# ScalarE centers half the nodes and VectorE scales them all, in the opening of a graph layer on one core

## What was changed

For slices 0 and 1 of x, ScalarE adds the negated mean into `h_sb` and then squares the slice in one instruction; before, it squared x with the mean as bias, tile by tile, and later computed relu(rstd * x + shift) tile by tile. VectorE now scales all four slices; `shift` is gone. VectorE's order changes: the sum of slice 0 comes before `take_rows`, all means and subtractions come before the first `count_below`, and the variance of slice 0 just before it. `rest_of_h` and `rest_of_rest` each stand one batch earlier, and ScalarE's `take_part` calls move ahead accordingly.

```diff
--- before.py
+++ after.py
@@ -168,7 +168,6 @@
         ident_b = sb("ident_b", [P, P], bf16)
 
         mean = sb("mean", [P, NT])
-        shift = sb("shift", [P, NT])
         var = sb("var", [P, NT])
         std = sb("std", [P, NT])
         rstd = sb("rstd", [P, NT])
@@ -228,10 +227,9 @@
         const_made, pool_step, dve_step = sem("const_made"), sem("pool_step"), sem("dve_step")
         comb_made, comb_out = sem("comb_made"), sem("comb_out")
         first_made, rows_found, rows_made_idx = sem("first_made"), sem("rows_found"), sem("rows_made_idx")
-        mean_made, mean_sub, squared, var_made, std_made, scale_made = (
-            sem("mean_made"), sem("mean_sub"), sem("squared"), sem("var_made"), sem("std_made"), sem("scale_made"))
-        h_made, h_scaled, h_out, part_made, rest_made = (
-            sem("h_made"), sem("h_scaled"), sem("h_out"), sem("part_made"), sem("rest_made"))
+        mean_made, centered, mean_sub, squared, var_made, std_made = (
+            sem("mean_made"), sem("centered"), sem("mean_sub"), sem("squared"), sem("var_made"), sem("std_made"))
+        h_made, h_out, part_made, rest_made = sem("h_made"), sem("h_out"), sem("part_made"), sem("rest_made")
         rest_in_parts = sem("rest_in_parts")
         bias_added = sem("bias_added")
         rows_in = [sem("rows_in0"), sem("rows_in1")]
@@ -339,8 +337,7 @@
                                          dst[PER:E].rearrange("(p e) -> p e", e=PER)[:, 0:1]).then_inc(next_in, 16)
                         sp.dma_start(dst_sb[ROWP - 1:ROWP, PER:PER + 1],
                                      dst[E - 1:E].rearrange("(p e) -> p e", e=1)).then_inc(next_in, 16)
-                        sp.wait_ge(h_made, SLICES - ACT_SLICES)
-                        sp.wait_ge(h_scaled, ACT_SLICES)
+                        sp.wait_ge(h_made, SLICES)
                         sp.dma_start(h_dram.rearrange("(t p) f -> p t f", p=P), h_sb[:, :, :]).then_inc(h_out, 16)
                     if j >= 2:
                         store_rows(j - 2)
@@ -358,14 +355,16 @@
                 for rows in row_groups:
                     act.dma_start(comb_dram[0:E, :].rearrange("(p e) w -> p (e w)", p=ROWP)[rows, :],
                                   comb_sb[rows, :].bitcast(i32)).then_inc(comb_out, 16)
-                for s in range(ACT_SLICES):
-                    act.wait_ge(mean_made, s + 1)
-                    for t in range(CUTS[s], CUTS[s + 1]):
-                        last = nc.scalar.activation(sq_sb[:, t, :], x_sb[:, t, :], ACT.Square, bias=mean[:, t:t + 1])
-                    last.then_inc(squared, 1)
-                for s in range(ACT_SLICES, SLICES):
+                for s in range(SLICES):
                     at = slice(CUTS[s], CUTS[s + 1])
-                    act.wait_ge(mean_sub, s - ACT_SLICES + 1)
+                    if s < ACT_SLICES:
+                        act.wait_ge(mean_made, s + 1)
+                        for t in range(CUTS[s], CUTS[s + 1]):
+                            last = nc.scalar.activation(h_sb[:, t, :], x_sb[:, t, :], ACT.Identity, bias=mean[:, t:t + 1])
+                        last.then_inc(centered, 1)
+                        act.wait_ge(centered, s + 1)
+                    else:
+                        act.wait_ge(mean_sub, s - ACT_SLICES + 1)
                     nc.scalar.activation(sq_sb[:, at, :], h_sb[:, at, :], ACT.Square).then_inc(squared, 1)
 
                 def root():
@@ -373,18 +372,9 @@
                     nc.scalar.activation(std[:, :], var[:, :], ACT.Sqrt, bias=eps_col[:, 0:1],
                                          scale=1.0 / F).then_inc(std_made, 1)
 
-                def scale():
-                    act.wait_ge(scale_made, 1)
-                    for s in range(ACT_SLICES):
-                        for t in range(CUTS[s], CUTS[s + 1]):
-                            last = nc.scalar.activation(h_sb[:, t, :], x_sb[:, t, :], ACT.Relu,
-                                                        bias=shift[:, t:t + 1], scale=rstd[:, t:t + 1])
-                        last.then_inc(h_scaled, 1)
-
                 def take_part(part):
                     if part == 0:
-                        act.wait_ge(h_made, SLICES - ACT_SLICES)
-                        act.wait_ge(h_scaled, ACT_SLICES)
+                        act.wait_ge(h_made, SLICES)
                         nc.scalar.copy(h_parts[:, :, 0, :], tops(h_sb)).then_inc(part_made, 1)
                     else:
                         act.wait_ge(rest_made, 1)
@@ -435,7 +425,7 @@
 
                 root()
                 take_codes(0)
-                scale()
+                take_part(0)
                 for j in range(DTS + 1):
                     f = j - 2
                     if f >= 0:
@@ -450,8 +440,6 @@
                         if u == 2 and f >= 0:
                             relu(f)
                         if j == 0 and u == 2:
-                            take_part(0)
-                        if j == 0 and u == 5:
                             take_part(1)
                         if u == 8:
                             take_rel(j)
@@ -553,8 +541,8 @@
 
                 def add_bias(f):
                     tiles = slice(2 * f, 2 * f + tiles_in(f))
+                    pool.wait_ge(centered, ACT_SLICES)
                     pool.wait_ge(mean_sub, SLICES - ACT_SLICES)
-                    pool.wait_ge(h_scaled, ACT_SLICES)
                     pool.wait_ge(w_in, 80)
                     nc.gpsimd.tensor_tensor(x_sb[:, tiles, :], x_sb[:, tiles, :],
                                             bc(b2_all[:, :].rearrange("p (o f) -> p o f", o=1), [P, tiles_in(f), F]),
@@ -595,15 +583,19 @@
                     count = CUTS[s + 1] - CUTS[s]
                     return bc(ap[:, CUTS[s]:CUTS[s + 1]].rearrange("p (t o) -> p t o", o=1), [P, count, F])
 
-                def find_mean(s):
+                def sum_features(s):
                     at = slice(CUTS[s], CUTS[s + 1])
                     dve.wait_ge(x_in[s], 16 * x_slice_dmas(s))
                     chain(nc.vector.tensor_reduce(mean[:, at], x_sb[:, at, :], AX.X, ALU.add))
+
+                def negative_mean(s):
+                    at = slice(CUTS[s], CUTS[s + 1])
                     return nc.vector.tensor_scalar(mean[:, at], mean[:, at], -1.0 / F, None, ALU.mult)
 
                 def subtract_mean(s):
                     at = slice(CUTS[s], CUTS[s + 1])
-                    chain(find_mean(s))
+                    sum_features(s)
+                    chain(negative_mean(s))
                     nc.vector.tensor_tensor(h_sb[:, at, :], x_sb[:, at, :], per_node(mean, s),
                                             ALU.add).then_inc(mean_sub, 1)
 
@@ -615,9 +607,7 @@
                 def normalize():
                     dve.wait_ge(std_made, 1)
                     chain(nc.vector.reciprocal(rstd[:, :], std[:, :]))
-                    by_act = slice(0, CUTS[ACT_SLICES])
-                    nc.vector.tensor_tensor(shift[:, by_act], mean[:, by_act], rstd[:, by_act], ALU.mult).then_inc(scale_made, 1)
-                    for s in range(ACT_SLICES, SLICES):
+                    for s in range(SLICES):
                         part = h_sb[:, CUTS[s]:CUTS[s + 1], :]
                         nc.vector.scalar_tensor_tensor(out=part, in0=part, scalar=0.0, in1=per_node(rstd, s),
                                                        op0=ALU.max, op1=ALU.mult).then_inc(h_made, 1)
@@ -669,8 +659,7 @@
                     nc.vector.tensor_reduce(cnt[j % 2][:, 0:n], below[j % 2][:, 0:n, :], AX.X, ALU.add).then_inc(cnt_made, 1)
 
                 def rest_of_h():
-                    dve.wait_ge(h_made, SLICES - ACT_SLICES)
-                    dve.wait_ge(h_scaled, ACT_SLICES)
+                    dve.wait_ge(h_made, SLICES)
                     nc.vector.tensor_tensor(rest_sb, h_sb[:, :, :], tops(h_sb), ALU.subtract).then_inc(rest_made, 1)
 
                 def rest_of_rest():
@@ -778,15 +767,17 @@
                 nc.vector.memset(eps_col[:, :], EPS)
                 find_rows()
                 pack_src()
+                sum_features(0)
                 take_rows()
-                for s in range(ACT_SLICES):
-                    find_mean(s).then_inc(mean_made, 1)
-                for s in range(ACT_SLICES, SLICES - 1):
+                negative_mean(0).then_inc(mean_made, 1)
+                sum_features(1)
+                negative_mean(1).then_inc(mean_made, 1)
+                for s in range(ACT_SLICES, SLICES):
                     subtract_mean(s)
+                variance(0)
                 count_below(0)
                 set_pointers(0)
-                subtract_mean(SLICES - 1)
-                for s in range(SLICES):
+                for s in range(1, SLICES):
                     variance(s)
                 count_below(1)
                 set_pointers(1)
@@ -796,9 +787,9 @@
                 for j in range(DTS):
                     for b in range(batches_of(j)):
```

(4 more changed lines are left out.)

## The program it belongs to

```python
def reference(x, src, dst, edge_attr_64, W1, b1, W2, b2):
    h = jnp.maximum(_layernorm(x, axis=-1), 0.0)
    msg = h[src] + edge_attr_64
    agg = jax.ops.segment_sum(msg, dst, num_segments=x.shape[0])
    return x + jax.nn.relu(agg @ W1 + b1) @ W2 + b2
```

## Where the time went without the edit

| | |
|---|---|
| time, median of 3 runs | 523.41 us (523.13 to 524.75) |
| the profiled execution | 523.8 us, span 522.0 us |
| PE busy | 464.7 us (89%) |
| DVE busy | 433.5 us (83%) |
| ACT busy | 385.8 us (74%) |
| POOL busy | 341.6 us (65%) |

### Profiler output for the unedited kernel

One profiled execution on the slowest core, in us unless ns is written; L12 is line 12 of the kernel. 1 busy time (PEld: TensorE's weight loads), 2 busy tenths in 40 slices (PEclk: granted clock), 3 DMA queues, 4 the chain that ended last, 5 costly groups with the idle time before them and its releaser, 6 DMA issues.

```text
span 522.0 us, 28262 instructions
## 1 busy us (share of the span) xinstructions
PE 464.7 (89%) x12541; PEld 408.7 (78%) x12541; DVE 433.5 (83%) x527; ACT 385.8 (74%) x525; POOL 341.6 (65%) x226
## 2 busy tenths in 40 slices
PE   1013799999999999999999999999999999999994
PEld 1003687888888888889888988888888888898884
DVE  4689986889988988898898889889889888969650
ACT  2579874877877787788787878778787877887820
POOL 5487998567696696678669668766966875215300
PEclk9999997999999999999999999999999999999998
DMA  9667037745554645655565565455546555545300
GB/s 199 193 193 213 8 103 185 200 125 156 150 140 137 188 118 156 155 148 137 139 178 131 140 166 138 138 155 155 153 121 173 141 145 159 141 126 131 99 1 12
DMA packets 142767, 73.70 MB, mean 141 GB/s; under 512 B 26780, under 2 KB 140686, under 8 KB 142518
## 3 DMA queue, kind: packets, MB, share of 16 engines
q1 hardware_dynamic: 139241, 65.32, 47.0%
q0 software_dynamic: 3168, 4.90, 3.8%
q10 hardware_dynamic: 234, 1.65, 0.9%
HBM read 66.98 MB, written 4.86 MB: 138 GB/s over the span
## 4 chain that ended last, share of the span: by engine, by line
PE 85%; DVE 4%; POOL 3%; DMA 3%; ACT 2%; issue 1%; SPq 0%; DVEq 0%
PE sum_ps L883 25%; PE sum_ps L905 21%; PE count_ps L870 18%; PE sum_ps L891 13%; POOL ell L539 3%; PE sum_ps L920 3%; PE sum_ps L927 3%; ACT h_sb L380 2%; DMA g<-in_dst,row_i 1%; PE sum_ps L855 1%; DMA dst_sb<-in_dst 1%; DMA ell<-comb_rows,ell_idx 1%; DVE counts L637 1%; DVE var L613 1%; DVE counts L674 1%
## 5 line engine op out<-in xcount | busy, mean ns | idle before, releaser
L432 ACT CAST counts<-count_ps 128x882 bf16<-128x882 f32 (+2 forms) x369 | 327.3, 973 | 59.9 <-PE count_ps L870 57.8
L712 DVE TENSOR_TENSOR lo_hot<-lo_table,codes 128x3328 bf16<-128x3328 bf16 (+3 forms) x123 | 232.9, 1894 | 42.8 <-PE count_ps L870 37.2
L539 POOL DMA_INDIRECT ell<-comb_rows,ell_idx x50 | 132.6, 2651 | 100.5 <-DVE ell_idx L684 71.3
L883 PE MATMUL sum_ps<-counts,h_parts 128*128 128x256 bf16 (+1 forms) x1225 | 145.3, 272 | 0.0
L870 PE MATMUL count_ps<-hi_hot,lo_hot 64*128 64x49 bf16 x6256 | 115.3, 184 | 21.6 <-DVE hi_hot L712 10.1
L870 PEld LDWEIGHTS count_ps<-hi_hot,lo_hot 64*128 64x128 bf16 x6256 | 98.1, 94 | 44.9 <-issue 28.2
L883 PEld LDWEIGHTS sum_ps<-counts,h_parts 128*128 128x128 bf16 x1225 | 114.3, 98 | 18.3 <-issue 0.2
L905 PE MATMUL sum_ps<-e_hot,edges 128*64 128x24 f32 x3528 | 114.1, 218 | 0.2 <-issue 0.2
L905 PEld LDWEIGHTS sum_ps<-e_hot,edges 128*64 128x64 f32 x3528 | 108.8, 139 | 2.9 <-issue 0.3
L519 POOL DMA_INDIRECT g<-in_dst,row_i x49 | 98.3, 2006 | 17.7 <-issue 11.5
L712 DVE TENSOR_TENSOR hi_hot<-hi_table,codes 128x1300 bf16<-128x1300 bf16 (+3 forms) x123 | 101.4, 824 | 0.0
(11 more groups left out here) (110 smaller groups left out, 201.1 us busy)
## 6 DMA issues: line engine op xcount, KB each, us to landing
edges<-in_edge_attr SPq DMA_DIRECT2D x294, 192.0 KB
h_rows<-h_sb SPq DMA_DIRECT2D x1, 1568.0 KB, 9.3
x_sb<-in_x SPq DMA_DIRECT2D x4, 384.0 KB, 10.2
out<-o_sb SPq DMA_DIRECT2D x24, 64.0 KB
comb_rows<-counts ACTq DMA_DIRECT2D x1, 1443.8 KB
dst_rows<-in_dst SPq DMA_DIRECT2D x49, 18.0 KB
ell<-comb_rows,ell_idx POOLq DMA_INDIRECT x50
g<-in_dst,row_i POOLq DMA_INDIRECT x49
```

The lines of the kernel that those rows point to most:

```text
L432: nc.scalar.copy(counts[j % 2][:, :, 0:2 * half].rearrange("p s (h i) -> p h s i", h=2)[:, :, :, first + a:first + b], count_ps[u % 3][:, ...
L539: nc.gpsimd.indirect_dma_start(out=ell[j % 2][0:rows, h, :, :].rearrange("p s w -> p (s w)"), out_offset=None, in_=comb_dram[:, :], in_off ...
L712: return nc.vector.tensor_tensor(out_ap.rearrange("p i (a t) -> p i a t", t=2), bc(table_ap.rearrange("p (o a t) -> p o a t", o=1, t=2), [ ...
L883: nc.tensor.matmul(sum_ps[m % 2][:, 0:cols], parts[:, s, 0:2 * F], counts[m % 2][:, s, 0:cols], start=(s == 0), stop=False, skip_group_che ...
```

## Timing with the edit

Run time stayed within half a per cent, up by 0.43%.

| | before | after |
|---|---|---|
| median | 524.13 us (27 runs, 521.86 to 528.16) | 526.34 us (27 runs, 523.85 to 534.0) |
| ratio to before | | 1.0043, 95% interval 1.0025 to 1.0062 |
| span of the profiled execution | 522.0 us | 524.2 us |
| DVE busy | 433.5 us | 436.3 us |
| ACT busy | 385.8 us | 379.9 us |

The kernel is slower by 0.43%, 2.2 us. The ratio is an estimate of its own with its interval, without one run of the changed kernel (534.0 us) that fell in a slower state; it is not the quotient of the medians. The time lies in the forecast range, but the likeliest case, no change, did not come true.

The account below looks back on a forecast made before the run. TensorE, unbroken from 70 us, starts after the third pair's gather, which VectorE's time to its counting steps bounds. Terms 0, +1.9, -0.2 and -1.4 gave +0.3 us (61.7 instead of 61.41); forecast 523.7 us, range 520.8 to 527.0.

Parts of the forecast that it names:

- the likeliest case, no change: Whole kernel: time within 0.3% of before, chance 0.45; the point forecast was 523.7 us.
- nothing is gained there: First slot match: statistics before 29.50 get about 3 us shorter, but the gather issued at 25.48 holds the match near 29.6.
- The term for this in the sum: First slot match: no gain counted from the shorter statistics, the match staying near 29.6 against 29.50.
- Its second half: First pair's slot gather: issue at 25.48 plus a later transfer's 4.12 us puts the match near 29.6.
- VectorE's extra scaling against ScalarE's dropped scaling: VectorE's normalizing: four passes instead of two +1.9, dropped shift -0.2, wait for ScalarE gone -1.4; sum +0.3 us.
- GpSimd's long gather ends where VectorE pauses, however early it starts: Third pair's slot gather, 16.11 us until 62.53: held up by VectorE, ending at VectorE's short counting steps at 61.41.
- the rival named as the strongest way to be slower: Third pair's pointers set near 50.0 instead of 46.1; a gather still taking 16 us moves the end nearly 4 us, to 527.3.
- The end moves with the opening: TensorE is busy without a break from 70 us; the change moves only that stretch's start, and the end with it, +0.3 us.

Follow-up runs that it names:

- the rests put back later: Changed kernel with `rest_of_h` and `rest_of_rest` one batch later on VectorE, as before, and ScalarE's two part copies with them: 526.36 us, ratio 1.0031.
- the division of work alone: Kernel before, except ScalarE centers and squares half the nodes and VectorE scales all four slices; old VectorE order and rests' place: 523.65 us, ratio 1.0022.
- two more sums: Changed kernel with the variance sum of slice 0 made three times instead of once, ahead of the first count: 531.0 us, ratio 1.0105.

## Review

### Why the prediction was right in its bookkeeping and wrong in its verdict

The main cause of the measured loss: VectorE's new order puts the mean, the subtraction and the first variance of x's last slice ahead of the first count, and that slice lands late. VectorE stood 3.03 us waiting for it, until 21.11; the count started at 24.18 instead of 22.20, the slot gather that waits for its pointers at 26.14 instead of 24.16, and the first slot match waited for that gather until 30.00 instead of running at 29.50. The change itself stands at 1.0043 times the time before (1.0025 to 1.0062). Two runs show the cause clearly. The changed kernel with its order kept, and the late slice brought by a second queue so that the wait is gone, gave 0.9977 (0.9947 to 1.0007). The changed kernel with 1.93 us more work ahead of the count gave 1.0105 (1.0067 to 1.0144). Two more agree, with intervals that overlap a little. The new order alone, in the kernel before, gave 1.0047 (1.0016 to 1.0077), and the changed kernel with only the count moved back ahead gave 0.9996 (0.9961 to 1.0030).

Point by point:

- **The step that failed: that matching the first slots needs the gather issued at 25.48 (GpSimd's second slot gather for the first pair), so that "nothing is gained there".** The issue time was taken over from the old trace, though the diff moves work in front of the count that releases the gather. It went to 27.45. What had to be asked was when the last slice of x lands. In the old kernel nobody waited for it, as it was wanted only at 23.00, but its issue at 11.0 us and the 9.4 to 10.6 us that its siblings took put it at 20.4 to 21.6, while VectorE was ready for it at 18.1. From there 3.1 us of moved work put the count at 23.5 to 24.7 by estimate, and it was measured at 24.18. The term for this in the sum was 0; at the match it measured +0.5 us in the changed kernel's profiled execution, +0.9 with the order alone and +1.5 with the rests put back later, as the slice was waited for until 21.11, 21.44 and 22.10.
- **Its second half was mis-sized as well.** The 4.12 us of a later transfer were used for the first one. The data were there 2.3 us after the issue (27.45 to 29.77 in the chain of waits), so the old match at 29.50 did not wait for its gather but for VectorE's own statistics. There was something to gain: with the wait gone, the match came at 27.66. The Trainium skill ("DMA: Bandwidth & Descriptors", section "Anatomy of one DMA — SWDGE (gpsimd) path") gives about 2.0 us fixed plus bytes at 436 GB/s; for the 64 KB of one slot gather that is an estimate of 2.15 us, and the trace's 2.3 us is near it.
- **VectorE's extra scaling against ScalarE's dropped scaling: right.** Forecast: +1.9, -0.2 and -1.4, together +0.3 us by the fourth pair's counting steps. The four passes took 3.63 us instead of 1.89, and the wait of 1.43 us for ScalarE is gone. From the first match to those counting steps it was 31.9 us in the kernel before and with the order alone, and 32.0 to 32.1 us in all six kernels with the new division: +0.1 to +0.2 us. The ratio with the division of work alone, 1.0022 (0.9991 to 1.0054), shuts out neither nothing nor 2 us.
- **GpSimd's long gather ends where VectorE pauses, however early it starts: right.** It started between 46.3 and 52.9 us and took 12.8 or 16.1 us, and in all eight traces it ended 1.1 us behind the start of the same short counting steps (62.53 for 61.41 before, 63.21 for 62.10 in the changed kernel). So the rival named as the strongest way to be slower, the third pair's pointers set 4 us later and the end with them, is out: in the changed kernel the gather did start 4.0 us later, and it was 3.3 us shorter. The forecast range reached up to 527.0 us on account of that rival, so that the measured 526.34 lies in it is in part luck. The Trainium skill ("GPSIMD Engine Reference", Specifications) says that GpSimd shares its way to SBUF with VectorE and meets contention where VectorE reads two SBUF inputs. The trace agrees: the one-hot compares and the rests have two inputs from SBUF, and a GpSimd instruction of 1x2 elements took 1.96 us beside such a compare and 0.21 us elsewhere.
- **The end moves with the opening: right, but not one to one in a single trace.** From 70 to 515 us TensorE was busy for 441.6 of 445 us in the kernel before, so little is left there to take a delay back. At 62 us the changed kernel was 0.69 us behind, at 77 us 0.75 and at 157 us 1.04.

Slower had been given a chance of 0.27, and no change 0.45. What stays open is part of the size. The profiled execution shows 0.7 us of delay by 62 us, and the medians differ by 2.2 us. The traces side by side (us; one profiled execution each):

| kernel | first match | fourth pair's counting steps | first copy of sums | first to fifth copy | TensorE's stops, 78 to 158 | granted clock, 78 to 158 | ratio |
|---|---|---|---|---|---|---|---|
| changed, slice by a second queue | 27.66 | 59.74 | 76.33 | 79.1 | 1.2 | 0.96 | 0.9977 |
| division of work alone | 29.30 | 61.32 | 77.50 | 81.8 | 3.8 | 0.96 | 1.0022 |
| before | 29.50 | 61.41 | 77.54 | 79.3 | 1.6 | 0.96 | 1 |
| changed, count back ahead | 29.65 | 61.67 | 78.51 | 78.9 | 2.7 | 0.98 | 0.9996 |
| changed | 30.00 | 62.10 | 78.29 | 79.6 | 2.9 | 0.98 | 1.0043 |
| order alone | 30.38 | 62.30 | 78.48 | 77.5 | 2.4 | 1.00 | 1.0047 |
| changed, rests back later | 31.01 | 63.05 | 79.35 | 78.3 | 3.1 | 1.00 | 1.0031 |
| changed, two more sums | 32.45 | 64.54 | 80.73 | 81.9 | 3.6 | 0.96 | 1.0105 |

A part of the rest is that the slice lands at different times: in four traces of this order the wait lasted 3.03, 3.31, 3.36 and 4.01 us, and the changed kernel's own trace had the shortest. From the first row to the last the match moved by 4.8 us and the time by 1.28%, 6.7 us: about 1.4 us for each (an estimate; the intervals allow 0.9 to 1.9). A match that comes 0.5 to 1.5 us late would then cost 0.7 to 2.1 us, beside the 1.3 to 3.2 us of the changed kernel's interval.

The other part is the stretch behind 77 us, which lasted 77.5 to 81.9 us. It is made up of TensorE's stops (idle time with no releaser that the profile shows) and of the share of the clock that was not granted: take both off, and 74.5 to 75.2 us are left in all eight traces. Neither rises steadily down the table, and one trace for each cannot say whether a late opening brings more of them on average.

### What to carry to other kernels

When a diff moves work past the instruction that releases another engine, price first the data which the moved work waits for. A transfer that nobody waited for shows no wait in the old trace, but its issue time plus what its siblings took from issue to landing gives an estimate: here 20.4 to 21.6 us, and the wait ended at 21.1 to 22.1. An instruction of a microsecond, such as a count that sets a gather's pointers, belongs ahead of any bulk work that can wait for data, even when the bulk work is shorter in sum. And a late transfer can be brought forward by issuing it from a second engine's queue: here that took the wait of 3.03 us away, and the slice ahead of it was waited for 0.85 us instead.

### What the runs showed of the hardware

- GpSimd's indirect gather, 0.94 us when left alone, took 12.8 to 16.1 us where VectorE ran an unbroken row of two-input instructions. It ended 1.1 us after the start of VectorE's next short steps in all eight traces, whether it started at 46.3 or at 52.9 us. Which of these short steps lets it through no run separates.
- TensorE's granted clock fell for some microseconds in the stretch where the steady work begins and h is stored, at different places in six of the eight traces and not at all in the other two (order alone, rests back later). These windows of the kernel before and of the changed kernel show it (us, busy time of each engine and instructions, granted clock, DMA share, GB/s):

```profile
82.00:86.00 4.00, 2.99 (x54) 2.73 (x56) 3.20 (x4) 2.62 (x3) 3.93 (x4) 0.77 0.60 179
86.00:90.00 4.00, 3.94 (x95) 3.34 (x93) 3.72 (x8) 0.27 (x1) 3.23 (x5) 0.50 0.99 227
90.00:94.00 4.00, 4.00 (x76) 3.27 (x75) 1.11 (x1) 2.80 (x5) 2.22 (x4) 0.88 0.99 227
```

```profile
90.00:94.00 4.00, 3.23 (x92) 2.93 (x87) 3.32 (x3) 3.29 (x4) 0.75 (x3) 1.00 1.00 237
94.00:98.00 4.00, 2.84 (x57) 1.96 (x56) 2.12 (x3) 2.39 (x3) 1.74 (x1) 0.71 0.52 132
```

A value of 0.50 is the lower of the clock's two levels, 1.2 instead of 2.4 GHz. TensorE was short of work or stood still just before: 0.51 us twice in the kernel before, 1.93 us in the middle of a row of matmuls in the changed one, with no wait that the profile shows. With the order alone, the mean granted clock from 78 to 126 us was 1.00 and the span 521.8 us; with two more sums it was 0.93 and 529.8 us. But it was 0.93 in the kernel before as well, with a span of 522.0 us, and 1.00 with the rests back later, with 525.0 us, so the clock alone does not order the spans. What starts these stops was not tried. A hint: in six of the eight traces one stop, begun between 92 and 98 us, lasted 1.1 to 2.3 us, and each time it began 0.2 to 1.3 us after a 16 KB transfer on the profile's instruction queue (q8) had started. Such transfers come about every 4 us, so this proves nothing.
